# Two orders in a fused two-layer kernel: VectorE's operations in the sorting stage, and second-layer weights in sixteen loads in place of three

### What is the reference?

```python
# first layer: what the sorting stage computes (one chunk of 512 tokens, so only the initial W0, W1, W2 are read)
gq = silu(jnp.einsum('bhd,bcd->bhc', W0, qi))
hq = jnp.einsum('bhd,bcd->bhc', W2, qi)
o = jnp.einsum('boh,bhc->bco', W1, gq * hq)
...
raw_scores = jnp.einsum('bsd,ed->bse', u, centroids)
s = jax.nn.softmax(raw_scores + expert_biases, axis=-1)
topk_vals, topk_idx = jax.lax.top_k(s, TOP_K)            # 2 of 16 experts
routed = jnp.einsum('bse,bseo->bso', g_topk, xe)          # xe: a 256x256 product of each expert
...
# second layer: its weights are what the sixteen loads fetch
qkv = xn @ w_qkv                                          # 256 x 3072
out = out @ w_out                                         # 1024 x 256
```

### What was edited?

In the sorting stage, on VectorE alone: the unit's second hidden product goes ahead of `choose` (in odd steps) and of `settle_places` (in even steps); `choose` goes behind the reduction of the squares, right ahead of where `choose_second` stands; and the first operation of `settle_places`, which reads the count out of PSUM and releases TensorE's second part of the count, becomes `first_places`, placed behind the scaling of the queries. In the experts' stage, the second layer's weights come in sixteen loads of 256 KB, one after each third pair from pair 9 to pair 54, in place of three loads after pairs 16, 28 and 40. The waits in `settle` count the sixteen.

```diff
+    def load(self, sp, io, i):
+        n = 3 * H * DH
+        if i < 12:
+            j, k = i // KD, i % KD
+            sp.dma_start(self.raw[:, k * n + j * S:k * n + (j + 1) * S], io["w_qkv"][k * P:(k + 1) * P, j * S:(j + 1) * S]).then_inc(self.w_in[0], 16)
+        else:
+            j = i - 12
+            at = slice(KD * n + j * S, KD * n + (j + 1) * S)
+            sp.dma_start(self.raw[:, at].rearrange("p (q n) -> p q n", n=D),
+                         io["w_out"].rearrange("(q p) n -> p q n", p=P)[:, 2 * j:2 * j + 2]).then_inc(self.w_in[1], 16)
...
-            def settle_places(q):
-                r, here = q % 2, slice(q * TB, (q + 1) * TB)
+            def first_places(q):
+                r = q % 2
                 need(v, c_pe, 2, q, 1)
                 route_op(q, 16, v.tensor_tensor(spot[:, r], psC[:, 0, 0:TB * NE].rearrange("p (t e) -> p t e", t=TB),
                                                 in_tiles(ebase[:], TB), ALU.add))
+
+            def settle_places(q):
+                r, here = q % 2, slice(q * TB, (q + 1) * TB)
                 route_op(q, 17, ...
...
+                if s % 2 == 0 and 0 <= s // 2 < GN:
+                    first_places(s // 2)
                 weights_low(s - 3)
...
-                if s % 2 == 1 and 0 <= (s + 1) // 2 < GN:
-                    choose((s + 1) // 2)
+                if 0 <= s < NU:
+                    hidden_product(s, 1)
                 if s % 2 == 0 and 0 <= s // 2 < GN:
                     settle_places(s // 2)
-                if 0 <= s < NU:
-                    hidden_product(s, 1)
                 if 0 <= f3 < NU:
                     need(v, r_act, 3, f3, 3)
                     v.tensor_reduce(sums[:, f3 % 4, :, 0:FH], ...
+                if s % 2 == 1 and 0 <= (s + 1) // 2 < GN:
+                    choose((s + 1) // 2)
...
-                if n in (16, 28, 40):
-                    second.load(sp, (n - 16) // 12)
+                if n % 3 == 0 and 0 <= n // 3 - 3 < 16:
+                    second.load(sp, io, n // 3 - 3)
```

More of the change, by code:

```diff
@@ L133, in __init__ @@
         n, m = 3 * H * DH, HP * D
-        self.sources = [(slice(k * n, (k + 1) * n), io["w_qkv"][k * P:(k + 1) * P, :]) for k in range(KD)]
-        self.sources.append((slice(KD * n, KD * n + m), io["w_out"].rearrange("(q p) n -> p q n", p=P)))
         self.pieces = []
@@ L999, in split_high @@
                 if k is None:
-                    a.wait_ge(second.w_in[1], 16)
+                    a.wait_ge(second.w_in[1], 16 * 4)
                     a.activation(hi, source, ACT.Copy).then_inc(w_act, 1)
                 else:
-                    a.wait_ge(second.w_in[0], 16 * KD)
+                    a.wait_ge(second.w_in[0], 16 * 12)
                     a.wait_ge(gamma_dve, 1)
```

### What does the profiler show before the change?

The page is one execution under the profiler, slowest core; times in us unless marked ns, Lnnn a source line. Parts: engine busy times, 40 slices in busy tenths (PEclk is TensorE's granted clock), DMA queues, the critical chain, the costliest instruction groups (busy, mean ns, idle before and its releaser), DMA issues.

```text
span 2906.7 us, 46455 instructions
## 1 busy us (share of the span) xinstructions
PE 2753.3 (95%) x13570; PEld 2047.2 (70%) x13570; DVE 2100.0 (72%) x3550; ACT 1859.0 (64%) x2684; POOL 1973.5 (68%) x1177
## 2 busy tenths in 40 slices
PE   6999788687999999999999999999999999999997
PEld 4555588575677777777777777777777777777775
DVE  6998565895777777777777777777777777777774
ACT  4665222333777777777777777777777777777774
POOL 4777500772677777777777777777777777777775
PEclk9999899898999999999999999999999999999998
DMA  4442588893222232222222222222222322232221
GB/s 141 144 164 100 178 267 266 264 310 106 48 55 65 50 73 44 66 51 69 44 69 52 65 49 68 60 53 67 51 68 44 73 48 66 44 74 52 60 57 43
DMA packets 250639, 266.71 MB, mean 92 GB/s; under 512 B 95985, under 2 KB 196593, under 8 KB 250097
## 3 DMA queue, kind: packets, MB, share of 16 engines
q1 hardware_dynamic: 238192, 231.47, 30.3%
q0 software_dynamic: 12288, 33.57, 3.5%
HBM read 123.37 MB, written 73.92 MB: 68 GB/s over the span
## 4 chain that ended last, share of the span: by engine, by line
PE 73%; POOL 1%; ACT 1%; DVE 1%; DMA 0%; issue 0%; POOLq 0%; SPq 0%; ACTq 0%; DVEq 0%
PE psV_b L1640 8%; PE psV_b L1635 8%; PE psV_b L1636 8%; PE psS_b L1623 8%; PE psS_b L1622 8%; PE psN_b L1608 8%; PE psY_b L1568 4%; PE psX_b L1568 4%; PE psY_b L1569 4%; PE psY_b L1570 4%; PE psX_b L1569 4%; PE psX_b L1570 4%; POOL pp_lo_b L1378 1%; PE psN_b L1690 1%; DVE vals_lo_b L1540 0%
## 5 line engine op out<-in xcount | busy, mean ns | idle before, releaser
L1378 POOL TENSOR_TENSOR pp_lo_b<-pf_b,pp_hi_b 128x1024 fp32r<-128x1024 f32 x512 | 1236.4, 2415 | 579.0 <-ACT pp_hi_b L1413 492.5
L1499 DVE TENSOR_REDUCE negmax_b<-psN_b 128x2 fp32r<-128x1024 f32 x512 | 626.7, 1224 | 331.8 <-PE psN_b L1608 323.9
L1408 ACT ACTIVATE pf_b<-psS_b 128x1024 f32<-128x1024 f32 x512 | 525.8, 1027 | 225.8 <-PE psS_b L1623 222.6
L1622 PE MATMUL psS_b<-qA_b,kA_b 128*128 128x512 f32 x1024 | 405.5, 396 | 6.5 <-DVE qB_b L1523 5.2
L1623 PE MATMUL psS_b<-qB_b,kB_b 68*128 68x512 f32 x1024 | 406.5, 397 | 0.0
L1636 PE MATMUL psV_b<-pp_hi_b,vals_lo_b 128*64 128x512 f32 x1024 | 403.3, 394 | 0.0
L1635 PE MATMUL psV_b<-pp_hi_b,vals_hi_b 128*65 128x512 f32 x1024 | 401.9, 392 | 1.4
L1429 ACT ACTIVATE kA_b<-psX_b 64x512 fp32r<-64x512 f32 x256 | 151.9, 593 | 286.9 <-PE psX_b L1570 283.8
L1640 PE MATMUL psV_b<-pp_lo_b,vals_hi_b 128*65 128x512 f32 x1024 | 320.2, 394 | 5.0 <-POOL pp_lo_b L1378 5.0
L1608 PE MATMUL psN_b<-kA_b,qA_b 128*128 128x512 f32 x1024 | 322.3, 396 | 1.8 <-DVE negmax_b L1499 1.5
L1413 ACT ACTIVATE pp_hi_b<-pf_b 128x1024 fp32r<-128x1024 f32 x256 | 271.6, 1061 | 8.1
(11 more groups left out here) (209 smaller groups left out, 5652.2 us busy)
## 6 DMA issues: line engine op xcount, KB each, us to landing
kA_b<-kA_b SPq DMA_DIRECT2D x128, 256.0 KB, 3.0
qB_b<-qA_b SPq DMA_DIRECT2D x128, 256.0 KB, 2.9
inverse_b<-inverse_dram SPq DMA_DIRECT2D x256, 128.0 KB, 3.0
xs_e<-rows_dram SPq DMA_DIRECT2D x144, 128.0 KB, 3.6
results_dram<-ys_e SPq DMA_DIRECT2D x72, 256.0 KB, 3.8
x_a<-x_dram SPq DMA_DIRECT2D x16, 512.0 KB, 4.2
part_dram<-x_s SPq DMA_DIRECT2D x32, 256.0 KB, 2.0
acc_s<-part_dram SPq DMA_DIRECT2D x32, 256.0 KB, 4.7
```

What stands on the lines that cost most here:

```text
L1378: pool.tensor_tensor(pp[1][:, c], pf[:, c], pp[0][:, c].bitcast(F32), ALU.subtract).then_inc(pl_pool, 1)
L1408: a.activation(pf[:, c], psS[:], ACT.Exp).then_inc(exp_act, 1)
L1499: v.tensor_reduce(negmax[:, n.slot(2), 2 * c:2 * c + 2], psN[:], AX.X, ALU.max, negate=True).then_inc(mx_dve, 1)
L1622: pe.matmul(psS[:, t], kA[:, s, keys], qA[:, s], start=True, stop=False)
```

### What were the times without the change?

| what | value |
|---|---|
| median of three runs | 2901.79 us (2899.79 to 2910.07) |
| the profiled execution | 2908.44 us, its span 2906.7 us |
| busy PE / DVE / ACT / POOL | 95% / 72% / 64% / 68% |
| 100 to 150 us (sorting): busy PE, DVE, ACT, POOL | 46.45, 46.39, 33.04, 38.48 us of 50 |
| first and last transpose of sorted rows in the experts' stage | 336.1 and 491.3 us |
| loads of sorted rows | 144 of 128 KB, median 3.6 us to landing |
| stores of results | 72 of 256 KB, median 3.8 us |
| loads of w_qkv into w_raw | 2 of 1536 KB, median 9.9 us |
| load of w_out into w_raw | 1 of 1024 KB, 8.3 us |

### What did the forecast say?

VectorE was taken to bound the sorting stage, and rows queued behind large weight loads to delay the experts' stage. Gains of 4 and 13 us gave 2901.8 - 4 - 13 = 2885 us, 8 times in 10 between 2874 and 2894.

### Faster or slower?

The kernel needs nearly the same time, 0.48% less.

The kernel with the change takes 2891.88 us (median of 8 runs, 2887.49 to 2897.93); the kernel before, 2904.32 us in 8 runs of the same sessions. The ratio is 0.9952, with a 95% interval of 0.9941 to 0.9963: about 13.9 us less (10.7 to 17.1); the two medians themselves lie 12.4 us apart.

What follows compares the result with a forecast made beforehand.

Steps and rivals of the forecast that it cites:

- within 0.5%: Whole kernel: the case that its time changes by no more than 0.5% either way, given a chance of 0.34.
- the faster case: Whole kernel: the case that it gets faster by over 0.5%, given a chance of 0.62.
- That both savings come off the end: Sorting and experts' stages: each stands behind a barrier, so savings of 4 and 13 us both shorten the kernel.
- Sorting: the idle time of VectorE is what can be saved, and the late first sum causes part of it: Sorting stage: VectorE waits 8.0 us for the tanh, partly through TensorE's 7.4 us wait for the count's sum; gain 4 us.
- Sorting: the second product moved up costs next to nothing: Sorting stage: the second hidden product, moved up, meets a tanh that has just ended, so next to nothing is lost.
- Loads: 18 us lost to the three large ones: Experts' stage: pairs behind the three large weight loads lose 6.7, 7.1 and 4.5 us against 1.905 us a pair.
- Loads: sixteen small ones cost 5 us: Experts' stage: 1.94 us a pair by bytes costs 2 us over 48 pairs, 5 us allowed; gain 13 us.
- The slower side: Experts' stage: transfers without slack keep TensorE waiting at every pair, 2.2 us a pair, lower clock, ending at about 2912 us.

### Why was the prediction right, and where it missed?

The main cause of the measured 13.9 us is two gains of about equal size that add up. The new order of VectorE's work in the sorting stage alone gives 5.8 us (ratio 0.9980), and one operation is enough for it, the places' first sum (0.2 us; it reads the count out of PSUM), which no longer holds up TensorE: moved up alone, it made eleven mid-stage units of 256 tokens take 98.15 us in place of 100.33, and the kernel 0.9969 of its time. The sixteen spaced weight loads alone give 6.7 us (0.9977): the experts' stage takes 148.6 us in place of 155.2, as no large load stands ahead of the sorted rows any more. The rows issued right behind a large load took 7.2 to 9.7 us to land, those right behind one of the sixteen a median of 4.2 us.

- **The time.** Forecast 2885 us, 17 us less; measured 2891.88, 13.9 us less. The range, 2874 to 2894, held it; 0.48% is just inside the "within 0.5%" that was given 0.34, not the faster case that was given 0.62. The forecast started from 2901.8 us, the median of three runs; over eight it is 2904.32.
- **That both savings come off the end.** Right: at the experts' first transpose 5.9 us were saved, at its last 13.4, and nothing was given back by the end of that stage.
- **Sorting: the idle time of VectorE is what can be saved, and the late first sum causes part of it.** Right. With the sum alone moved up, VectorE's wait for the tanh went from 8.0 us in 14 waits to 3.9 us in 3, none of them between 120 and 262 us; the mid-stage wait, 0.33 us in each group of two units, is gone. The forecast read TensorE's wait for the sum from the row of its weight loads, 7.4 us in 14 waits; its products waited 4.3 us in 8. Forecast was a gain of 4 us, measured 5.8, with an interval (2.3 to 9.0) that holds both.
- **Sorting: the second product moved up costs next to nothing.** Right for the change as made, where the sum had moved ahead of it: the eleven units took 98.46 us with the whole order and 98.15 with the sum alone. With the sum left behind it, the moved product cost 46 us, as TensorE waited up to 2 us for the sum and ran its next product partly at the lower clock (3.60 us in place of 1.96). The forecast did not ask what stood behind the product in VectorE's queue.
- **Loads: 18 us lost to the three large ones.** Right: 45 pairs of 128-row tiles took 2.308 us each, pairs without a load 1.905, and the difference over 45 is 18.1 us.
- **Loads: sixteen small ones cost 5 us.** This is the step that failed. The forecast took the pace from bytes alone, 612 KB at 315 GB/s, 1.94 us a pair, allowed little more, and held that the queue of rows would not run dry. Measured were 2.158 us, and 45 times 0.253 is 11.4 us. 18.1 less 11.4 is 6.7, the measured gain, where 13 was forecast. TensorE still waited for rows, 8.6 us in five waits of up to 2.6 us, and the transfers moved 287 GB/s on average over these 95 us, not 315 (329 in the busiest 10 us, so one queue can carry it). With the same loads issued by ScalarE a pair took 1.963 us at 314 GB/s, nearly the forecast pace, and the stage 140.3 us. So more than the bytes was at work. What the sum left out is that a transfer also costs its issuer time: SyncE spends 0.65 us on each load, in order, ahead of the loads of the rows. That this time, and not the queue of their own that ScalarE's loads get, makes the difference is not shown: the rows landed no sooner with ScalarE as issuer (4.6 us against 4.1), which argues for it, while SyncE waited 10.2 us of the 95 for results, so it was not the limit throughout. As whole kernels, the two ways to issue were 0.9962 and 0.9977 of the time before, with intervals that overlap.
- **The slower side,** TensorE waiting a little at every pair with no slack in the transfers, at 2.2 us a pair, with 2912 us at the end: the pace came near it (2.158), but the 2912 does not follow from it. At 2.2 us a pair, 48 pairs lose 14 us, against the 18 us lost before, so this pace alone is still a gain; and the granted clock, 0.96 over that stretch, took nothing like the rest.

The rule of the Trainium skill, "DMA: Bandwidth & Descriptors", section "Rules for kernel authors", that at least 1 MiB per transfer gives the most bandwidth, points the other way from this change. Here the loads of 1.5 MB and 1 MB lost to sixteen of 256 KB, since what counted was not their own rate but the rows behind them; when the sixteen were issued in three bursts, waits of 2.4 to 3.6 us behind each burst returned and the kernel took 1.0001 of the time before. There the rows landed 4.7 to 5.2 us after their issue, but SyncE spent 2.2 to 3.9 us on issuing each burst before it came to them. So by these traces the small size freed the rows from waiting in the transfers, and the spacing kept them from waiting for their issuer. How much size alone gives is open, as that kernel's one traced execution had its stage at 149.9 us.

### What carries over to other kernels?

A background load beside small loads that an engine waits for belongs in small pieces, spaced out. Its cost is counted twice: its bytes against the transfer rate, and its issue time (0.65 us a load here) against the issuer's. An engine with idle time is worth trying as the issuer; here it shortened the stage by 8.3 us in one trace of each. In an engine's fixed order, look for the small operation that another engine waits for at the head of a long row, and move that one; moving the large ones around it can cost more than it gives. A wait added to TensorE has to be priced with what its next products may take at the lower clock: here 1.3 us a group for the wait, and 1.7 us more where the clock fell.

### What did the runs show of the hardware that was not expected?

With the second hidden product alone moved up, TensorE waited 1.2 to 2.0 us for the first sum once in each of the stage's 16 groups. In 11 of them its next four products then took 3.2 to 3.8 us, partly at the lower clock; in the other 5 they took 1.9 or 2.0 us, one of them (at 209.40 us) after a wait as long as the longest. In the kernel before, 8 waits of 0.54 us never brought the clock down. What decides between the two outcomes is not shown. Loads issued by ScalarE appear under a queue of their own (q10, 14.6% of the engines' time), and with two queues in use the transfer engines reached a busy share of 0.98 and 314 GB/s over 90 us, against 0.91 and 288 GB/s from one.
